# Expert stage: gates multiply the activations before the second product, which runs in fp32 with its weights stationary

**Profile.** One profiled execution on the slowest core, in us unless ns is written; L12 is line 12 of the kernel. 1 busy time (PEld: TensorE's weight loads), 2 busy tenths in 40 slices (PEclk: granted clock), 3 DMA queues, 4 the chain that ended last, 5 costly groups with the idle time before them and its releaser, 6 DMA issues.

```text
span 200.0 us, 5022 instructions; the slowest of 8 cores (197.2 to 200.0 us)
## 1 busy us (share of the span) xinstructions
PE 168.9 (84%) x2009; PEld 106.7 (53%) x2009; DVE 166.2 (83%) x325; ACT 115.6 (58%) x178; POOL 113.2 (57%) x157
## 2 busy tenths in 40 slices
PE   7758979989999999889989999999894999996400
PEld 4534644544454454443444445567694999896400
DVE  7795998899999988899588499765999597989594
ACT  2220354688598786955584576899992067860000
POOL 2299678002405003599192465785676697987962
PEclk9985999999999999997695799999998899999965
DMA  5620245004022504021020000000000000000002
GB/s 108 188 68 14 80 75 115 1 1 134 1 57 82 107 15 121 13 69 52 4 76 8 3 1 4 4 0 3 0 2 3 0 3 2 3 0 3 0 26 79
DMA packets 11945, 7.64 MB, mean 38 GB/s; under 512 B 1809, under 2 KB 11794, under 8 KB 11922
## 3 DMA queue, kind: packets, MB, share of 16 engines
q1 hardware_dynamic: 11634, 6.99, 13.5%
q10 hardware_dynamic: 288, 0.33, 0.9%
HBM read 3.58 MB, written 0.52 MB: 21 GB/s over the span
## 4 chain that ended last, share of the span: by engine, by line
PE 42%; DVE 32%; ACT 10%; issue 6%; POOL 4%; DMA 4%; SPq 1%; POOLq 0%; DVEq 0%; ACTq 0%
PE psum L668 12%; PE psum L550 7%; PE psum L624 6%; PE psum L652 5%; ACT pt L527 5%; PE psum L628 4%; DVE mx L828 4%; DVE hid L876 3%; POOL tmp L471 3%; DVE z L745 3%; DVE tmp L754 2%; DMA qk<-mt 2%; PE psum L577 2%; ACT hid_f L542 2%; PE psum L555 2%
## 5 line engine op out<-in xcount | busy, mean ns | idle before, releaser
L527 ACT ACTIVATE pt<-psum 128x1024 f32<-128x1024 f32 (+1 forms) x64 | 56.2, 916 | 15.1 <-PE psum L652 14.8
L825 DVE TENSOR_REDUCE mx<-psum 128x4 bf16<-128x1024 f32 x32 | 37.8, 1221 | 4.6 <-PE psum L624 4.5
L828 DVE TENSOR_REDUCE mx<-psum 128x6 bf16<-128x768 f32 x32 | 29.8, 955 | 7.0 <-PE psum L628 6.6
L668 PE MATMUL psum<-pt,v 128*32 128x256 f32 (+1 forms) x512 | 31.7, 373 | 0.0
L451 POOL TENSOR_TENSOR rstd<-ve,halfc 128x2 f32<-128x2 f32 (+1 forms) x11 | 10.0, 908 | 37.4 <-DVE ve L848 35.5
L440 POOL TENSOR_SCALAR_AFFINE_SELECT pt<-pt 128x512 f32<-128x512 f32 x32 | 21.7, 688 | 15.0 <-ACT pt L527 14.4
L624 PE MATMUL psum<-qk 31*128 31x256 f16 (+1 forms) x256 | 23.9, 273 | 2.8 <-DMA qk<-qs 1.1
L550 PE MATMUL psum<-w2s,hid 128*128 128x128 f16 x384 | 24.1, 226 | 2.2 <-DVE hid L876 1.9
L550 PEld LDWEIGHTS psum<-w2s,hid 128*128 128x128 f16 x384 | 23.4, 102 | 2.8 <-issue 2.1
L471 POOL TENSOR_TENSOR tmp<-tmp 128x512 f32<-128x512 f32 (+2 forms) x21 | 20.6, 980 | 5.8 <-DVE tmp L754 4.5
L550 PE MATMUL psum<-xs,w1s 128*128 128x256 f16 x192 | 22.9, 273 | 0.0
(11 more groups left out here) (114 smaller groups left out, 257.2 us busy)
## 6 DMA issues: line engine op xcount, KB each, us to landing
qk<-qs SPq DMA_DIRECT2D x24, 128.0 KB, 2.2
hid_f<-in_w SPq DMA_DIRECT2D x8, 128.0 KB, 3.1
tmp<-in_w SPq DMA_DIRECT2D x8, 128.0 KB, 3.0
xin<-in_x SPq DMA_DIRECT2D x4, 128.0 KB, 4.7
out<-z SPq DMA_DIRECT2D x3, 128.0 KB, 1.9
ropes<-in_rope SPq DMA_DIRECT2D x1, 256.0 KB, 4.9
qk<-mt SPq DMA_DIRECT2D x16, 4.0 KB
pt<-in_w_a ACTq DMA_DIRECT2D x1, 192.0 KB, 5.1
```

Source lines behind the costliest of these rows:

```text
L527: act.activation(pt[pt_at[at] % PT_SLOTS][:, :, 0:n], src, ACT.Exp, scale=SCALE).then_inc(a_free, 1)
L668: last = pe.matmul(ps[32 * j:32 * j + 32, start:T], v[u][:, kt, 2 * (J * (q // 2) + j) + q % 2, :], probs, start=kt == 0 and q % 2 == 0, s ...
L825: dve.tensor_reduce(mx[u][:, 1:3, heads], ps[:, :].rearrange("p (h t n) -> p t h n", t=TILES, h=2), AX.X, ALU.max).then_inc(d_free, 1)
L828: dve.tensor_reduce(mx[u][:, :, heads], blocks, AX.X, ALU.max).then_inc(d_free, 1)
```

**Starting point.**

| | us |
|---|---|
| median of 3 runs | 202.88 (202.0 to 203.97) |
| profiled execution, its own time | 201.77 |
| span of its slowest core, which the profile shows | 200.0 (cores: 197.2 to 200.0) |
| PE busy | 168.9 (84%) |
| PE weight loads busy | 106.7 (53%) |
| VectorE busy | 166.2 (83%) |
| ScalarE busy | 115.6 (58%) |
| GpSimd busy | 113.2 (57%) |
| DMA | 7.64 MB, mean 38 GB/s |

**Task.**

```python
x = layernorm(x + attention_a(x))              # with rotary embedding, bias
x1 = x
x2 = x1 + causal_attention(layernorm(x1, ln1_w))
xf = layernorm(x2, ln2_w)
rw, sel = top_k(softmax(xf @ router_w), 2); rw = rw / rw.sum(-1)
h = gelu(einsum('nc,ecf->enf', xf, w1e))       # 8 experts, 128 -> 256
y_all = einsum('enf,efc->nec', h, w2e)         # 8 experts, 256 -> 128
y = (take_along_axis(y_all, sel) * rw[:, :, None]).sum(1)
out = layernorm(x1 + x2 + y)
```

**Patch.** The second product now has w2 stationary in fp32 and the hidden values of all 256 tokens moving; all 16 blocks of hidden rows add up in one PSUM bank, so experts are summed there. The result is transposed (channels by tokens): ScalarE copies it and two PE transposes turn it back. The gates multiply the hidden values beforehand. For that a unit's gates go to DRAM and are read back to all 128 partitions. Of the 16 chunks GpSimd multiplies 13, VectorE 3. Gelu is taken once, in fp32. The two largest logits are found by rank, from all pairs of logits. The split of w2, the low halves, the `busy` products of stage A and the separate last half tile are gone; the last unit is stored whole. The list of steps is another throughout, and `max_chunk` takes chunks of heads in another order. The diff's core:

```diff
-A qk 1 1 | A in 3 | W vals 1 | W split 2 | W bias 0 | A max 0 0 | W busy 0 | W vals 2 | A max 0 1 | A max 0 2
-W busy 1 | A qk 2 0 | A v 0 | A qk 2 1 | A max 0 3 | A pack 0 | A v 1 | A split 1 | W load 1 | A v 2 | A pack 1
-A max 0 4 | W busy 2 | A max 0 5 | A mt 0 0 | A max 0 6 | W busy 3 | A xpb 0 | W load 2 | A qk 3 0 | A exp 0 0
...
+B exp 3 5 | B ut 2 | B exp 3 6 | B ot 2 | B exp 3 7 | B pv 3 1 | B proj 2 | B pv 3 2 | B pv 3 3 | B ut 3
+M spread 0 | M in 0 | B z 2 | B ot 3 | B proj 3 | M in 1 | B z 3 | M keep 1 | M spread 1 | M logits 0 | M rank 0
+M route 0 | M in 2 | M keep 2 | M up 0 0 | M logits 1 | M spread 2 | M in 3 | M logits 2 | M up 0 1 | M up 0 2
+M keep 3 | M up 0 3 | M up 1 0 | M rank 1 | M up 1 1 | M up 1 2 | M up 1 3 | M down 0 0 | M logits 3 | M down 0 1
+M rank 2 | M up 2 0 | M weigh 0 0 | M up 2 1 | M up 2 2 | M weigh 0 1 | M up 2 3 | M weigh 0 2 | M down 1 0
+M weigh 0 3 | M route 1 | M weigh 1 0 | M rank 3 | M weigh 1 1 | M down 1 1 | M weigh 1 2 | M weigh 1 3 | M up 3 0
+M weigh 2 0 | M weigh 2 1 | M weigh 2 2 | M route 2 | M spread 3 | M weigh 2 3 | M up 3 1 | M up 3 2 | M weigh 3 0
+M route 3 | M weigh 3 1 | M out 0 | M weigh 3 2 | M down 2 0 | M end 0 | M weigh 3 3 | M up 3 3 | M out 1
+M down 2 1 | M down 3 0 | M out 2 | M end 1 | M end 2 | M down 3 1 | M out 3 | M end 3
...
-P_STEPS = {("W", "busy")}
-BUSY_PRODUCTS = 6
...
-    vector_lows = {x for x in steps if x[1] == "up" and (x[2] == UNITS - 1 or x[3] % 2 == 1)}
+    vector_weighs = {(UNITS - 2, 3), (UNITS - 1, 1), (UNITS - 1, 3)}
...
-        w2s = sb("w2s", [P, 2, NF, C], f16)
+        w2s = sb("w2s", [P, NF, C])
...
-        hid = each("hid", [P, 2, NF, T], f16, n=2)
-        hid_f = each("hid_f", [P, UPS, T], n=2)
-        tmp = each("tmp", [P, E, C], n=2)
+        hid = each("hid", [P, NF, T], n=2)
+        gates = each("gates", [P, TILES, P, E], n=2)
+        gates_dram = [nc.dram_tensor(f"gates_dram{u}", [TILES, P, E], f32, kind="Internal").ap() for u in range(UNITS)]
+        yt = each("yt", [P, T], n=2)
...
-            *(("w2", tuple((w2_f[i][:, cut(n, NF // 2, W_PIECES)], w2[:, cut(W_PIECES * i + n, NF, 2 * W_PIECES)]) for n in (k, k + 1)))
-              for i in range(2) for k in (0, 2)),
+            *(("w2", tuple((w2s[:, cut(n, NF, 2 * W_PIECES)], w2[:, cut(n, NF, 2 * W_PIECES)]) for n in (k, k + 1))) for k in (0, 2, 4, 6)),
...
+        def weigh_halves(u, c):
+
+            for i in range(TILES):
+                rows = hid[u % 2][:, UPS * c:UPS * (c + 1), i * P:(i + 1) * P].rearrange("p (e k) n -> p e k n", k=2)
+                share = gates[u % 2][:, i, :, 2 * c:2 * c + 2].rearrange("p n e -> p e n").unsqueeze(2).to_broadcast([P, 2, 2, P])
+                yield rows, share
...
+                if step == "keep":
+                    sp.wait_ge(gate_done, u + 1)
+                    sp.dma_start(gates_dram[u].rearrange("t p e -> p t e"), gate[u][:, :, :]).then_inc(gates_stored[u], 16)
+                if step == "spread":
+                    if u >= 2:
+                        wait_weighed(sp, u - 2, UPS - 1)
+                    sp.wait_ge(gates_stored[u], 16)
+                    for i in range(TILES):
+                        every = gates_dram[u][i].rearrange("p e -> (p e)").unsqueeze(0).to_broadcast([P, P * E])
+                        sp.dma_start(gates[u % 2][:, i, :, :].rearrange("p n e -> p (n e)"), every).then_inc(gates_spread[u], 16)
...
-                if at == ("W", "split", 4):
-
-                    pool.wait_ge(loaded["w2"], loads_of["w2"])
-                    for i in range(2):
-                        pool.tensor_scalar(w2_f[i], w2_f[i], W2_SCALE, 0.0, ALU.mult, ALU.add).then_inc(w2_scaled, 1)
-                    for i in range(2):
-                        pool.wait_ge(w2_high, i + 1)
-                        pool.tensor_tensor(w2s[:, 1, half_of(i, NF), :], w2_f[i], w2s[:, 0, half_of(i, NF), :], ALU.subtract).then_inc(w2_split, 1)
...
+                if step == "weigh" and (u, args[1]) not in vector_weighs:
 
                     c = args[1]
-                    pool.wait_ge(a_free, a_done(*at))
-                    chunk = slice(UPS * c, UPS * (c + 1))
-                    pool.tensor_tensor(hid[u % 2][:, 1, chunk, :], hid_f[c % 2][:, :, :], hid[u % 2][:, 0, chunk, :], ALU.subtract).then_inc(pool_low, 1)
+                    pool.wait_ge(gates_spread[u], 16 * TILES)
+                    pool.wait_ge(a_free, a_done("M", "up", u, c))
+                    for rows, share in weigh_halves(u, c):
+                        last = pool.tensor_tensor(rows, rows, share, ALU.mult)
+                    last.then_inc(pool_weighed, 1)
...
-                    n = TILES * u + i
-                    pool.wait_ge(d_free, d_done("M", "down", u, i))
-                    t = tmp[n % 2]
-                    for half in (4, 2, 1):
-                        link(pool.tensor_tensor(t[:, 0:half, :], t[:, 0:half, :], t[:, half:2 * half, :], ALU.add))
-                    pool.tensor_tensor(acc[u][:, i, :], t[:, 0, :], x12[u][:, i, :], ALU.add).then_inc(summed, 1)
-                    pool.wait_ge(summed, n + 1)
+                if step == "rank":
+                    pool.wait_ge(ranked, u + 1)
+                    pool.tensor_tensor(odds[u][:, :, :], ec[:, :, :], fall[u][:, :, :], ALU.pow).then_inc(odds_done, 1)
...
 
                         act.wait_ge(d_free, d_done(s, "ut", u - 1))
                     act.activation(ut[s][:, args[1] // 2, :], ps[:, 0:T], ACT.Copy).then_inc(a_free, 1)
+                if step == "logits":
+                    act.activation(lg[u][:, :, :], ps[:, 0:TILES * E].rearrange("p (t e) -> p t e", e=E), ACT.Copy).then_inc(a_free, 1)
...
-                    n = UPS * u + c
-                    if n >= 2:
-
-                        act.wait_ge(*low_made("M", "up", (n - 2) // UPS, (n - 2) % UPS))
-                    src = ps[:, :].rearrange("p (c n) -> p c n", c=UPS)
-                    act.activation(hid_f[n % 2][:, :, :], src, ACT.Gelu)
-                    act.activation(hid[u % 2][:, 0, UPS * c:UPS * (c + 1), :], src, ACT.Gelu).then_inc(a_free, 1)
+                    act.activation(hid[u % 2][:, UPS * c:UPS * (c + 1), :], ps[:, :].rearrange("p (c n) -> p c n", c=UPS), ACT.Gelu).then_inc(a_free, 1)
+                if step == "down" and not opens(at):
+                    if u >= 2:
+
+                        act.wait_ge(d_free, d_done("M", "out", u - 2))
+                    act.activation(yt[u % 2][:, :], ps[:, 0:T], ACT.Copy).then_inc(a_free, 1)
...
-                if step == "busy":
-
-                    for _ in range(BUSY_PRODUCTS):
-                        pe.matmul(ps[:, 0:T], nc.const_aps.tensor(1.0, [P, P], b16), nc.const_aps.tensor(1.0, [P, T], b16), start=True, stop=True)
...
-                if step in ("down", "rest"):
-                    i = TILES - 1 if step == "rest" else args[1]
-                    if i == 0:
-
-                        for c in range(UPS):
-                            pe.wait_ge(*low_made("M", "up", u, c))
-                        if u == 0:
-                            pe.wait_ge(w2_split, 2)
-                    experts = range(E // 2, E) if step == "rest" else range(E // 2 if at == LAST_TILE else E)
-                    for n, e in enumerate(experts):
-                        for k in range(2):
-                            f = 2 * e + k
-                            last = three(ps[:, n * C:(n + 1) * C], lambda a: hid[u % 2][:, a, f, i * P:(i + 1) * P], lambda b: w2s[:, b, f, :],
-                                         start=k == 0, stop=k == 1)
+                if step == "down":
+                    half = args[1]
+                    if (u, half) == (0, 0):
+                        pe.wait_ge(loaded["w2"], loads_of["w2"])
+                    wait_weighed(pe, u, 2 * half + 1)
+                    for f in range(NF // 2 * half, NF // 2 * (half + 1)):
+                        last = pe.matmul(ps[:, 0:T], w2s[:, f, :], hid[u % 2][:, f, :], start=f == 0, stop=f == NF - 1)
+                    if half == 1:
+                        last.then_inc(full, 1)
+                if step == "out":
+                    pe.wait_ge(a_free, a_done("M", "down", u, 1))
+                    for i in range(TILES):
+                        last = pe.transpose(ps[:, i * P:(i + 1) * P], yt[u % 2][:, i * P:(i + 1) * P], idf[:, :])
...
-            def gated(dst, ps, i, es, u):
-
-                n = es.stop - es.start
-                return dve.tensor_tensor(dst[:, es, :], ps[:, 0:n * C].rearrange("p (e c) -> p e c", e=n),
-                                         gate[u][:, i, es].unsqueeze(2).to_broadcast([P, n, C]), ALU.mult)
...
-            def choose(n, src, u):
-
-                link(dve.tensor_reduce(best[:, n, :], src, AX.X, ALU.max))
-                if n == 1:
-                    dve.tensor_tensor(diff[u][:, :], best[:, 1, :], best[:, 0, :], ALU.subtract).then_inc(diff_done, 1)
-                for i in range(TILES):
```

(114 more changed lines are left out.)

99 lines of the change are left out of this document (32 added, 67 removed).

**Effect.** Slower: a run takes 2.3% more time than it did.

| | before | after |
|---|---|---|
| median | 202.44 us (4 runs, 201.53 to 203.97) | 207.25 us (4 runs, 207.11 to 207.46) |
| ratio | | 1.023 (95% interval 1.016 to 1.030) |
| profiled execution: its time, span of the slowest core | 201.77, 200.0 us | 207.46, 205.7 us |

The changed kernel is slower, by 4.8 us. Every ratio rests on executions in which neither die was slowed (two to nine of a kernel), and of the kernel with the busy products put back the profiled execution was a slowed one, so that its trace is used for the attention stages alone.

The account below looks back on a forecast made before the run. GpSimd was taken as the bound: start near 155 us, 34 plus 3 of work to near 192, then 3.4 for half a unit's products and a tail of 6, span 202; 3 more make 205 us, range 197 to 212.

Parts of the forecast that it names:

- GpSimd is the new bound: Last stage: GpSimd's 13 chunks of two 128x512 fp32 gate products set the end, 39 us or 29 on a cheaper row.
- PE stands idle meanwhile: Last stage: PE idles while GpSimd multiplies, since the second products wait for those chunks in the list.
- the 64 fp32 products at 27 us: Second product on PE: 64 products of two passes of 256 columns, about 0.11 us a pass, 27 us against 22.7.
- GpSimd's start: Last stage: first logits at about 142 us, then 4 to rank and route, 2 to store, 7 to read back; near 155.
- the new order: Attention stages: the effect of the new order of steps, which the prediction said it couldn't price.
- GpSimd's work: Last stage: gate products at a middling cost of 34 us plus about 3 for powers, ending near 192.
- A third term: Whole kernel: 3 us added to the span of 202, as the measured time before was 3 us over the span.
- The tail of 6 us: End of the last stage: copy, transposes, add, statistics, power and store take 6 us, a gain of 6.5.
- off the path or worth a us or two: Attention stages: losing the busy products and the w2 split is off the path or costs a us or two.

**Why the prediction was right in its range and how its steps fared.**

The main cause of the 4.8 us: the new expert stage, from the last projection to the end, takes 77.6 us where the old one took 57.3 (7.4 of the 20.3 are up chunks that used to run before that projection), and what it can't go below is the chain of multiplications by the gates, 49.0 us from GpSimd's first product to VectorE's last. Before the chain lie 15.5 us of logits, ranking, power, store and spreading of the gates; behind it lie 7.0 us until PE's last second product ends, and a tail of 6.1. With only the second products halved the stage still took 74.2 us, since the chain kept its 48.3. Of the 5.7 us by which the span grew, 3.3 are PE's lowered clock at the end (the last product ended at 199.6 us where 192.6 + 3.7 = 196.3 would do at the full clock), and 2.4 would be left without it, by this estimate. Attention, ending 14.6 us sooner, paid back most of the 20.3.

- "GpSimd is the new bound": it held as the floor of the stage, though in the measured execution it led only until 171 us. With half the second products the kernel still took 1.011 of the time before, and the last product waited 3.7 us for the last multiplication. Where PE started 3.3 us sooner with the same work the time was 1.022, and its waits for GpSimd grew from 2.8 to 10.3 us. At the full clock, in a core of that run and in one of a run with a cheap operation for the power, the last product waited 1.8 and 2.0 us for the last multiplication. Halving the multiplications took the kernel to 0.971, but the clock rose with it; at a like clock 4 to 7 of the 11.5 us in the stage are theirs.
- "PE stands idle meanwhile": this step failed. In the changed kernel PE waited only 2.8 us for multiplications and ran from 171 to 199.6 us without a gap, ending 7 us after the last multiplication where a second product at the full clock needs 3.7. The prediction put the 64 fp32 products at 27 us; they were busy for 35.3. Its own 0.11 us a pass make 28.2, and eight half units at the full clock, 3.69 us each, are 29.5; the other 5.8 are the lower clock, 4.38 us a half unit at 0.81, where all eight cores stood from 180 to 190 us, and 5.41 for one behind a wait. The lower clock is a term left out, worth 3.3 us of the end. The Trainium skill, "TensorE: Matmul & The Clock Gate", Part 1, tells of a peak-current limiter that takes a whole die to 13/16 of the clock. The 0.81 measured here agrees; the whole die doesn't in every run, since with a subtraction in place of the power cores 0 and 1 stood at 0.81 and cores 2 and 3 of the same die at 1.00 from 160 to 180 us. What brings it on isn't settled either: with half the multiplications the same fp32 products ran at 1.00 on all cores from 160 to 180 us.
- GpSimd's start, predicted near 155 us: it was 143.6, so the prediction was 11.4 too late. The way from the last projection to the first product was 15.5 us, where the prediction's own terms give 12.3 (155 less 142.7); two more powers of 2.9 us each stand in GpSimd's order right ahead of it and end at 143.6. What it missed is that attention ended 14.6 us sooner, and it had said that it couldn't price the new order.
- GpSimd's work, predicted 34 + 3 us: it was 46.9 (143.6 to 190.5), so the prediction was 10 too short. It split the difference between two rows. The one of the same form, 1.5 us for 128x512 fp32, was right: 26 products at a median of 1.517 us are 39.4, slower ones beside VectorE's make it 42.2, and a power of 2.9, another of 0.7 and a wait of 1.1 are the rest. The row of another form (2.2 us for 128x1024 with a 16-bit operand and output) didn't carry over.
- The two errors, 11.4 late and 10 short, cancel: GpSimd ended at 190.5 us where 192 was said. The range held the time, 207 against 205, but for a good part by that. A third term also came out by luck: 3 us were added for the time above the span, a median laid beside another execution's span, where in one and the same execution it is 1.8 (207.5 less 205.7, and 201.8 less 200.0 before). The predicted span of 202 was 3.7 short.
- The tail of 6 us: 6.1 (199.6 to 205.7), against 12.5 before. This gain came.
- The busy products "off the path or worth a us or two": put back at other places, they raised the clock of 20 to 40 us from 0.50 to 1.00 and brought no gain; the last projection came some 2 us later, and the kernel took 210 and 211 us. The split of w2 was in no run put back.
- Left open: how much exactly of the 11.5 us belongs to the halved multiplications (4 to 7 by the above), what lowers the clock, and what besides the five moved up chunks made attention 7.2 us shorter. No run took these apart. Nor was another split tried: VectorE has 3 of the 16 chunks and was busy for 21.7 of the chain's 49.0 us.

**What to carry to other kernels.**

Work moved ahead of a matmul is paid in series. Both kernels have 16 chunks of 128x1024 between gelu and the second product. In the kernel before they were the low halves, busy for 14.0 us on VectorE (10 chunks) and 13.3 on GpSimd (6), and could start as soon as gelu was done; the gates came behind the product, 9.9 us on VectorE, with the sums over the experts, 20.6 on GpSimd. Now they are the multiplications by the gates, 42.2 us on GpSimd (13 chunks) and 9.9 on VectorE (3), and none can start before the gates are on all partitions. Price such a chain by the row of exactly its form, and add up start, chain and end separately, since a right total may rest on wrong terms that cancel. When two engines are both full to the end, cut each one alone and then look at the clock of the run before giving the difference to the cut. Moving one step without changing any work leaves the work alone, but look too at what else that step delays.

**What the runs showed of the hardware.**

- Multiplications by the gates on GpSimd and VectorE slow each other. GpSimd's 128x512 fp32 product takes 1.51 us alone and up to 2.43 while VectorE multiplies; VectorE's takes 1.06 to 1.09 at best and up to 2.42. Small VectorE operations grew too: two normalisations took 3.01 us beside GpSimd's products and 0.60 without. The Trainium skill, "SBUF — State Buffer", section "SBUF: two separate sides", says that a VectorE instruction with two SBUF inputs contends with a GpSimd instruction that reads SBUF, over a port pair held for a whole instruction. The trace agrees as far as it goes: 2.43 and 2.42 are near 1.51 plus 1.08, one waiting for the other.
- GpSimd's power costs by the element: 2.90 us for 16 a partition, 0.70 for 2, where a subtraction of the 16 takes 0.22.
- 512 KB of gates read back from DRAM to all partitions landed in a median of 4.4 us, two transfers at once; 198 GB/s from 139 to 149 us.
- With half the second products, four fp32 products behind a wait of 3.7 us took 3.75 us, as long as eight take at the full clock; the granted clock there was 0.56 on average.
- TensorE's lower clock cost nothing where the engine had to wait anyway: cores at 0.81 and at 0.89 from 145 to 160 us, where PE waited for multiplications, took the same 77.6 us for the stage.
